# In a step of shared tiles, VectorE adds an earlier tile's output into x before it multiplies by silu, not after

## The chip, the core and the metric

The kernel runs on one core of one Trainium2 chip. The metric is the time of one execution in device microseconds (us). Three runs of the kernel before the change took 618.4, 619.62 and 621.14 us, so the median is 619.62 us.

## What is computed

Four sequences of 1024 tokens, 128 wide, go through a feed-forward block, causal attention, and the same feed-forward block again, each behind a layer norm and added to x:

```python
x = x + 0.5 * ffn(layernorm(x))
x = x + attention(layernorm(x))          # one head of 128, causal, per sequence
x = x + 0.5 * ffn(layernorm(x))

def ffn(x):                               # 1024 tokens of one sequence here: a "unit"
    gates = sigmoid of the two best of 8 router scores, 0 elsewhere
    routed = sum over experts e of (silu(g_e x @ w_in_e) * (g_e x @ w_swiglu_e)) @ w_out_e
    shared = (silu(x @ w_in_sh.T) * (x @ w_swiglu_sh.T)) @ w_out_sh.T
    return shared + routed
```

## The kernel before

Each of the two feed-forward passes over the four sequences is a **unit**: units 0 to 3 are the first pass, 4 to 7 the second. A unit has 8 shared tiles of 128 tokens (the dense FFN of all tokens) and 23 expert tiles of 128 rows (tokens sorted by expert). The order of all 248 tiles is written out by hand: shared 0 and 1, experts 0 and 1, shared 2, experts 2, shared 3, and so on; experts 6 and 7 and last the shared tiles of units 6 and 7.

Tiles run through a software pipeline, one **step** per tile. In step i every engine runs four slots in the order LOW, PRODUCTS, RESULTS, TURN:

- PRODUCTS: TensorE makes the two first products of tile i (lines 787 to 789; for a shared tile six matmuls of 256 columns), ScalarE takes silu of one half (line 714), and VectorE multiplies silu by the other half (line 1230, called the product below; `wide` for a shared tile, `hid` for an expert tile).
- RESULTS: TensorE makes the output y of tile g = i - 3 (line 931) into the one PSUM tile `ps_y`. For a shared tile VectorE adds half of y into x (line 1238, called the add below) and counts `shared_added`; for an expert tile ScalarE copies y out (line 722). TensorE begins y of a tile only when `ps_y` of the tile before has been read: for a shared tile it waits for `shared_added`, that is for the add.
- TURN: transposes of gathered rows and of `hid`, and the low half of the rows on VectorE (line 1033).

TensorE begins the first products of tile i when the product of tile i - 2 is done, and y of a shared tile when the products of its pair are.

Between the slots a program written out by hand puts **side parts**: layer norm and routing of a later unit, the combine, the projections of the attention. All engines walk the same list in the same order, and each executes its own share of it in order. VectorE's routing parts that matter here, in their order, are `scores` (lines 1105, 1108), `top` (1112), `top_at` (1117), `expert`, `onehot`, `member` (1138), which TensorE's rank matmuls (834) wait for, then `count_i` (1151), `gate` (1147), which starts two multiplications on GpSimd (590), `tiles_i` (1154), `tiles_f` (1157), `tiles_end` (a scan, 1160), `rank`, `picked`, `slot` (1200) and `owner`. In the first run `ln` (1091) of unit 1 is normalised on VectorE for transposes on TensorE (813).

The list is cut into five runs of tiles, 0 to 69, 70 to 100, 101 to 131, 132 to 162 and 163 to 247. The first has 16 shared tiles at its head and 8 at its end, the next three have 8 at their ends, the last has 16 at its end. In the three steps behind the last tile of a run there are adds but no products; the attention of a sequence (score matmuls 975, transposes 987, products with v 999) begins between those steps.

Of the kernel before, what the change touches and what calls it, by code (L numbers as in the profile page):

```python
# [28 lines left out]
UNITS = 4  # L29
S = 1024  # L30
T = S // P
# [19 lines left out]
ALU = mybir.AluOpType  # L51
# [15 lines left out]
SHARED, EXPERT = "shared", "expert"  # L67
# [3 lines left out]
LOW, PRODUCTS, RESULTS, TURN = range(SLOTS)  # L71
RESULTS_LAG = 3
# [28 lines left out]
def make_tiles():  # L101


    shared = [[(u, SHARED, t) for t in range(T)] for u in range(LAST + 1)]
    routed = [[(u, EXPERT, j) for j in range(SLOT_TILES)] for u in range(LAST + 1)]
    tiles = []
    order = [shared[0], shared[1], routed[0], routed[1], shared[2]]
    for u in range(2, LAST - 1):
        order += [routed[u], shared[u + 1]] if u + 1 < LAST - 1 else [routed[u]]
    for part in order:  # L110
        tiles += part
    return tiles + routed[LAST - 1] + routed[LAST] + shared[LAST - 1] + shared[LAST]


TILES = make_tiles()


def expert_no(g):

    u, kind, j = TILES[g]  # L120
    return u * SLOT_TILES + j
# [6 lines left out]
def shared_no(g):  # L128

    u, kind, j = TILES[g]  # L130
    return u * T + j
# [6 lines left out]
def pair_end(n):  # L138
    return tile_of_shared(n | 1)
# [108 lines left out]
def build(nc, x_d, wqkv_d, bqkv_d, router_d, win_sh_d, wout_sh_d, wsw_sh_d, win_d, wsw_d, wout_d, out_d):  # L248
# [5 lines left out]
    with ExitStack() as ctx:  # L254
        def sb(name, shape, dt=F32):
            return ctx.enter_context(nc.sbuf_tensor(name, shape, dt))

        def sem(name):
            return ctx.enter_context(nc.semaphore(name))


        x = sb("x", [P, UNITS * T, D])
# [96 lines left out]
        y_ps, y_done, shared_added = sem("y_ps"), sem("y_done"), sem("shared_added")  # L359
# [51 lines left out]
        ps_y = ps[:, Y_BANK, 0:D]  # L411
# [7 lines left out]
        def turn_bank(n, c0, c1):  # L419
            return ps[:, TURN_BANK + n % 2, c0:c1]  # L420

        def rows_of(g):

            n = ROWS_TURN[g] % TURNED_BUFS
            return rowsT_hi[:, n, :], rowsT_lo[:, n, :]
# [593 lines left out]
        def _(dve):  # L1019
# [11 lines left out]
            def low(out, whole, high):  # L1031

                return nc.vector.tensor_tensor(out, whole, high.bitcast(F32), ALU.subtract)  # L1033
# [182 lines left out]
                nc.vector.tensor_tensor(to, to, got[:, :, k, :], ALU.add).then_inc(combined, 1)  # L1216

            def step(i, slot, g0, g1):
                if slot == PRODUCTS and g0 <= i < g1:
                    dve.wait_ge(silu_done, i + 1)  # L1220
                    if TILES[i][1] == SHARED:
                        n = shared_no(i)
                        to = wide[:, n % WIDE_BUFS, :]
                        if n >= WIDE_BUFS:
                            dve.wait_ge(y_ps, pair_end(n - WIDE_BUFS) + 1)
                    else:
                        to = hid[:, i % 2, :]
                        if i >= 2 and TILES[i - 2][1] == EXPERT:
                            dve.wait_ge(turned_ps, HIDDEN_TURN[i - 2] + 1)
                    nc.vector.tensor_tensor(to, silu[:, i % 2, :], ps[:, MID_BANK + i % 2, F:2 * F], ALU.mult  # L1230
                                            ).then_inc(hid_done, 1)
                g = i - RESULTS_LAG
                if g0 <= g < g1:
                    u, kind, j = TILES[g]
                    to = x[:, (u % UNITS) * T + j % T, :]
                    if kind == SHARED and slot == RESULTS:
                        dve.wait_ge(y_ps, g + 1)
                        nc.vector.scalar_tensor_tensor(to, ps_y, 0.5, to, ALU.mult, ALU.add).then_inc(shared_added, 1)  # L1238
                if slot == TURN and (i, g0) in TURN_OF_STEP:
                    n = TURN_OF_STEP[i, g0]  # L1240
                    _, new = TURNS[n]
                    if new is not None:
                        dve.wait_ge(rowsT_hi_done, expert_no(new) + 1)
                        hi, lo = rows_of(new)
                        low(lo, turn_bank(n, F, F + P), hi).then_inc(rowsT_lo_done, 1)
# [19 lines left out]
            for s in PROGRAM:  # L1265
                if s[0] == SETUP_LOW:
                    setup_low()
                elif s[0] == WEIGHTS:
                    weights_part(s[3])
                elif s[0] == ROUTE:  # L1270
                    route_part(*s[1:])
                elif s[0] == ATTN_IN:
                    attn_in_part(*s[1:])
                elif s[0] == COMBINE:
                    combine_part(s[1], s[3])
                elif s[0] == STEP:
                    step(*s[1:])
                elif s[0] == ATTN:
                    attn(*s[1:])
# [21 lines left out]
```

## Time and profile before

| | |
|---|---|
| profiled execution | 617.47 us |
| its span, first to last instruction | 615.7 us |
| median of three runs | 619.62 us |
| TensorE matmul busy | 531.8 us (86%) |
| TensorE weight load busy | 450.1 us (73%) |
| VectorE busy | 358.6 us (58%) |
| ScalarE busy | 343.8 us (56%) |
| GpSimd busy | 292.1 us (47%) |
| granted TensorE clock, mean | 0.95 |
| the chain that ended last, by engine | PE 61%, DVE 13%, issue 9%, POOL 7%, DMA 5%, ACT 3% |

In the profile PE is TensorE, PEld its weight loads, DVE VectorE, ACT ScalarE, POOL GpSimd. The busy shares are averages over stages in which different engines set the pace; the chain says which one does so where.

### The profile page before, as it was taken

The page shows a single profiled execution, that of the slowest core. Times are in us where ns is not written, and L with a number is a line of the kernel's source. Part 1 is how long each engine was busy: PE and PEld are TensorE (multiplying, and loading weights), DVE is VectorE, ACT ScalarE, POOL GpSimd, SP SyncE. Part 2 cuts the span into 40 slices and gives each one's busy share as a digit, 9 for nine tenths or more (in the row PEclk, how much of TensorE's full clock was granted, in tenths as well). Part 3 has the DMA queues.
Part 4 walks back from the last instruction along what each step waited for, and adds up shares of the span by engine and source line. Part 5 has one row for each costly group of instructions (what it writes and reads, how often), then busy time and mean ns, then how long its engine had stood idle before and what let it go on. Part 6 is the DMA issues. An engine that isn't in the chain of part 4 may idle for free.

```text
span 615.7 us, 11892 instructions
## 1 busy us (share of the span) xinstructions
PE 531.8 (86%) x3497; PEld 450.1 (73%) x3497; DVE 358.6 (58%) x1423; ACT 343.8 (56%) x1040; POOL 292.1 (47%) x291
## 2 busy tenths in 40 slices
PE   2568897996999899789999798998798979999992
PEld 2467786875867789667879667888577868987991
DVE  4578857665534764654754746655646574445463
ACT  3134564763655677335677255874255757887730
POOL 1068642178877410277510377500677027747254
PEclk9978998997999999979899899999799999999996
DMA  8911220523331220311220322223112124364243
GB/s 233 313 59 48 91 70 24 155 70 102 94 84 52 70 83 2 81 48 52 75 81 2 87 54 66 67 64 78 31 52 69 59 83 135 85 188 122 75 127 92
DMA packets 76557, 52.69 MB, mean 86 GB/s; under 512 B 5968, under 2 KB 72400, under 8 KB 76496
## 3 DMA queue, kind: packets, MB, share of 16 engines
q1 hardware_dynamic: 68304, 35.14, 20.0%
q0 software_dynamic: 8192, 16.79, 9.3%
q8 instruction: 31, 0.51, 0.4%
q14 instruction: 30, 0.25, 0.1%
HBM read 26.35 MB, written 25.56 MB: 84 GB/s over the span
## 4 chain that ended last, share of the span: by engine, by line
PE 61%; DVE 13%; issue 9%; POOL 7%; DMA 5%; ACT 3%; SPq 1%; POOLq 0%; ACTq 0%; DVEq 0%
PE ps L931 13%; PE ps L787 7%; PE ps L788 6%; PE ps L789 6%; PE ps L975 5%; PE ps L952 5%; POOL gath L601 5%; PE ps L999 4%; PE ps L987 3%; PE ps L947 3%; POOL slots L579 3%; PE ps L856 2%; DMA xs<-slots 2%; DVE tiles_f L1157 2%; PE ps L813 2%
## 5 line engine op out<-in xcount | busy, mean ns | idle before, releaser
L714 ACT ACTIVATE silu<-ps 128x256 f32<-128x256 f32 x248 | 95.9, 387 | 118.1 <-PE ps L789 117.1
L601 POOL DMA_INDIRECT gath<-slot_out,slot x128 | 122.7, 959 | 78.9 <-issue 58.6
L579 POOL DMA_INDIRECT slots<-xg,slot x128 | 127.1, 993 | 45.6 <-issue 37.8
L931 PEld LDWEIGHTS ps<-weights_out,hidT 128*128 128x128 f32 x736 | 109.5, 194 | 22.5 <-issue 9.5
L931 PE MATMUL ps<-weights_out,hidT 128*128 x736 | 117.2, 283 | 1.1 <-DVE x L1238 0.6
L590 POOL TENSOR_TENSOR xg<-ln,gate 128x1024 f32<-128x1024 f32 x16 | 30.0, 1895 | 171.2 <-DVE gate L1147 147.8
L787 PE MATMUL ps<-weights,rowsT_hi 128*128 x184 | 92.4, 502 | 11.0 <-DVE rowsT_lo L1033 10.6
L1230 DVE TENSOR_TENSOR hid<-silu,ps 128x256 f32<-128x256 f32 x184 | 76.9, 418 | 42.6 <-ACT silu L714 41.3
L1033 DVE TENSOR_TENSOR rowsT_lo<-ps,rowsT_hi 128x128 fp32r<-128x128 f32 x184 | 53.2, 289 | 74.1 <-ACT rowsT_hi L736 73.3
L734 ACT COPY hidT<-ps 128x256 f32<-128x256 f32 x184 | 69.0, 375 | 24.3 <-PE ps L952 19.1
L952 PE MATMUL ps<-ident,hid 128*128 128x128 f32 x368 | 71.9, 278 | 4.4 <-DVE hid L1230 4.4
L788 PE MATMUL ps<-weights,rowsT_lo 128*128 x184 | 74.0, 402 | 0.0
L789 PE MATMUL ps<-weights,rowsT_hi 128*128 x184 | 73.8, 401 | 0.0
L722 ACT ACTIVATE yb<-ps 128x128 f32<-128x128 f32 x184 | 51.4, 279 | 28.2 <-PE ps L931 21.9
L931 PE MATMUL ps<-weights_out,wide 128*128 128x128 f32 x256 | 46.7, 310 | 16.0 <-DVE x L1238 15.5
L736 ACT CAST rowsT_hi<-ps 128x128 fp32r<-128x128 f32 x184 | 50.7, 275 | 14.0 <-PE ps L947 14.0
L931 PEld LDWEIGHTS ps<-weights_out,wide 128*128 128x128 f32 x256 | 38.0, 212 | 23.2 <-DVE x L1238 17.2
L947 PE MATMUL ps<-ident,xs 128*128 128x128 f32 x184 | 51.2, 278 | 2.8 <-DMA xs<-slots 2.7
L1230 DVE TENSOR_TENSOR wide<-silu,ps 128x256 f32<-128x256 f32 x64 | 26.8, 419 | 45.9 <-ACT silu L714 27.9
L952 PEld LDWEIGHTS ps<-ident,hid 128*128 128x128 f32 x368 | 46.4, 143 | 7.5 <-DVE hid L1230 6.1
L787 PEld LDWEIGHTS ps<-weights,rowsT_hi 128*128 128x128 f32 x184 | 35.7, 194 | 18.1 <-issue 17.4
L787 PE MATMUL ps<-lnT_hi,weights 128*128 128x256 f32 x128 | 44.6, 348 | 3.4 <-DVE wide L1230 3.4
(117 smaller groups left out, 971.2 us busy)
## 6 DMA issues: line engine op xcount, KB each, us to landing
xs<-slots SPq DMA_DIRECT2D x40, 256.0 KB
slot_out<-yb SPq DMA_DIRECT2D x8, 768.0 KB, 4.5
slot_out<-yb SPq DMA_DIRECT2D x8, 704.0 KB, 4.5
x<-in_L_attn_x SPq DMA_DIRECT2D x4, 512.0 KB, 6.5
slots<-yb SPq DMA_DIRECT2D x4, 512.0 KB, 6.5
slots<-xg,slot POOLq DMA_INDIRECT x128
gath<-slot_out,slot POOLq DMA_INDIRECT x128, 2.5
out<-x SPq DMA_DIRECT2D x8, 256.0 KB
```

Of the source, the lines that this page charges most:

```text
L579: nc.gpsimd.indirect_dma_start(out=slots_d[u % 2][:, :], out_offset=bass.IndirectOffsetOnAxis(ap=slots[u % 3][:, k, t:t + 1], axis=0), in_ ...
L601: nc.gpsimd.indirect_dma_start(out=gath[:, u % 2, t, k, :], out_offset=None, in_=y_d[u % 2][:, :], in_offset=bass.IndirectOffsetOnAxis(ap= ...
L714: nc.scalar.activation(silu[:, i % 2, :], ps[:, MID_BANK + i % 2, 0:F], ACT.Silu).then_inc(silu_done, 1)
L734: nc.scalar.copy(hidT[:, n % TURNED_BUFS, :], turn_bank(n, 0, F)).then_inc(hidT_done, 1)
L787: nc.tensor.matmul(out, w_hi, m_hi, start=start, stop=False)
L788: nc.tensor.matmul(out, w_lo, m_hi, start=False, stop=False)
L789: return nc.tensor.matmul(out, w_hi, m_lo, start=False, stop=stop)
L931: last = nc.tensor.matmul(ps_y, hidden_of(g, c), out_weights_of(g, c), start=c == 0, stop=c == FC - 1)
L947: last = nc.tensor.transpose(ps[:, TURN_BANK + n % 2, F:F + P], xs[q % XS_BUFS][:, j % CHUNK, :], ident[:])
L952: last = nc.tensor.transpose(ps[:, TURN_BANK + n % 2, c * P:(c + 1) * P], hid[:, hidden % 2, c * P:(c + 1) * P], ident[:])
L1033: return nc.vector.tensor_tensor(out, whole, high.bitcast(F32), ALU.subtract)
L1230: nc.vector.tensor_tensor(to, silu[:, i % 2, :], ps[:, MID_BANK + i % 2, F:2 * F], ALU.mult).then_inc(hid_done, 1)
```

## The change

In the slot PRODUCTS of step i VectorE first waits for y of tile i - 3, if that is a shared tile, and adds it into x; only then does it wait for silu of tile i and form the product. Before, it formed the product in PRODUCTS, ran the side parts that stand behind this slot, and added in RESULTS. No instruction is added or taken away; 64 adds move. They pass the product (in 49 steps; 15 have none) and the side parts that stand between the two slots. TensorE, ScalarE, GpSimd and the DMA queues keep their programs.

```diff
             def step(i, slot, g0, g1):
+                g = i - RESULTS_LAG
+                if slot == PRODUCTS and g0 <= g < g1 and TILES[g][1] == SHARED:
+                    u, _, j = TILES[g]
+                    to = x[:, u % UNITS * T + j, :]
+                    dve.wait_ge(y_ps, g + 1)
+                    nc.vector.scalar_tensor_tensor(to, ps_y, 0.5, to, ALU.mult, ALU.add).then_inc(shared_added, 1)
                 if slot == PRODUCTS and g0 <= i < g1:
                     dve.wait_ge(silu_done, i + 1)
...
                     nc.vector.tensor_tensor(to, silu[:, i % 2, :], ps[:, MID_BANK + i % 2, F:2 * F], ALU.mult
                                             ).then_inc(hid_done, 1)
-                g = i - RESULTS_LAG
-                if g0 <= g < g1:
-                    u, kind, j = TILES[g]
-                    to = x[:, (u % UNITS) * T + j % T, :]
-                    if kind == SHARED and slot == RESULTS:
-                        dve.wait_ge(y_ps, g + 1)
-                        nc.vector.scalar_tensor_tensor(to, ps_y, 0.5, to, ALU.mult, ALU.add).then_inc(shared_added, 1)
```

## Rows read from the trace of the kernel before

**Rows 1.** Line 1238 (the add): durations min/median/max, and TensorE's total wait, times.

```profile
L1238 DVE SCALAR_TENSOR_TENSOR x<-ps,x x64: 257/284/292, 38.2 to 605.7; 128x128 f32<-128x128 f32 x64
...
  PE ps L931: 16.1, 17
```

**Rows 2.** Timeline, closing stretch: start, duration, engine, line, operation [idle before <- releaser].

```profile
593.06 0.62 PE L931 MATMUL ps<-weights_out,wide 128*128 128x128 f32 x4
593.68 0.42 DVE L1230 TENSOR_TENSOR wide<-silu,ps 128x256 f32<-128x256 f32 x1 [0.77 <-ACT silu L714]
594.01 0.28 DVE L1238 SCALAR_TENSOR_TENSOR x<-ps,x 128x128 f32<-128x128 f32 x1
594.35 0.52 PEld L931 LDWEIGHTS ps<-weights_out,wide 128*128 128x128 f32 x4 [0.16 <-DVE x L1238]
```

**Rows 3.** The chain that ended last, end of the kernel: start, duration, what.

```profile
609.09 2.47 DMA gath<-slot_out,slot
```

**Rows 4.** Timeline, steps 3 and 4 of the first run.

```profile
38.49 1.22 PE L931 MATMUL ps<-weights_out,wide 128*128 128x128 f32 x4 [0.68 <-DVE x L1238]
...
38.95 0.33 DVE L1091 TENSOR_SCALAR ln<-x,mv,rstd 128x128 f32<-128x128 f32 x1
...
39.51 1.06 PE L813 MATMUL ps<-ident,ln 128*128 128x128 f32 x4
39.75 0.29 DVE L1238 SCALAR_TENSOR_TENSOR x<-ps,x 128x128 f32<-128x128 f32 x1 [0.47 <-PE ps L931]
```

**Rows 5.** Timeline, steps 12 to 19 of the first run.

```profile
59.14 3.75 POOL L590 TENSOR_TENSOR xg<-ln,gate 128x1024 f32<-128x1024 f32 x2
...
61.18 1.74 DVE L1160 TENSOR_TENSOR_SCAN tiles_end<-ones_e,tiles_f 128x8 f32<-128x8 f32 x1
...
63.28 0.33 PE L947 MATMUL ps<-ident,xs 128*128 128x128 f32 x1 [1.25 <-DMA xs<-slots]
...
64.17 0.28 DVE L1033 TENSOR_TENSOR rowsT_lo<-ps,rowsT_hi 128x128 fp32r<-128x128 f32 x1
...
64.70 0.49 PE L787 MATMUL ps<-weights,rowsT_hi 128*128 x1
...
71.08 0.71 PE L931 MATMUL ps<-weights_out,hidT 128*128 x4 [0.61 <-DVE x L1238]
```

**Rows 6.** Timeline, shared tiles 93 to 100 at the end of the second run.

```profile
251.42 0.28 DVE L1238 SCALAR_TENSOR_TENSOR x<-ps,x 128x128 f32<-128x128 f32 x1
...
255.04 0.22 DVE L1138 TENSOR_TENSOR member<-onehot 128x64 bf16<-128x64 f32 x1
255.18 0.28 DVE L1238 SCALAR_TENSOR_TENSOR x<-ps,x 128x128 f32<-128x128 f32 x1
255.32 0.20 PE L834 MATMUL ps<-member,before 128*128 128x64 bf16 x1 [0.84 <-DVE member L1138]
...
257.87 0.17 DVE L1147 TENSOR_TENSOR gate<-gate_silu,gate_fix 128x16 f32<-128x16 f32 x1
...
258.12 3.75 POOL L590 TENSOR_TENSOR xg<-ln,gate 128x1024 f32<-128x1024 f32 x2 [35.82 <-DVE gate L1147]
...
260.16 1.74 DVE L1157 CAST tiles_f<-tiles_i 128x8 f32<-128x8 int32 x1
...
260.29 0.71 PE L931 MATMUL ps<-weights_out,wide 128*128 128x128 f32 x4 [1.76 <-DVE x L1238]
...
263.91 1.19 PE L975 MATMUL ps<-qkT 128*128 128x256 f32 x2 [0.37 <-DVE slot L1200]
```

**Rows 7.** Timeline, the same stretch at the end of the third run.

```profile
345.73 1.05 PE L931 MATMUL ps<-weights_out,wide 128*128 128x128 f32 x4
...
346.39 0.42 DVE L1230 TENSOR_TENSOR wide<-silu,ps 128x256 f32<-128x256 f32 x1 [1.24 <-ACT silu L714]
```

**Rows 8.** Stretches: length, busy (count) of PE, PEld, DVE, ACT, POOL, clock, DMA.

```profile
267.00:290.00 23.00, 22.48 (x140) 17.25 (x140) 9.45 (x25) 11.17 (x26) 17.43 (x19) 0.93 0.19 53
...
356.00:377.00 21.00, 20.20 (x136) 15.89 (x137) 8.89 (x23) 10.50 (x24) 15.82 (x18) 1.00 0.19 54
```

## The prediction

> **What bounds the kernel now.** I read the line of the add first, then the chain that ended last, then the timelines of the five stretches in which shared tiles run. The line says why one would touch the add: an add takes 0.284 us, and TensorE sat idle 16.1 us in 17 places until one had ended [rows 1]. The chain says where idle time of TensorE counts, and it differs by stretch.
>
> At the end of the kernel (tiles 232 to 247) TensorE does wait for the add in every second step: y ends at 593.68, the add begins only behind the product at 594.01, and the next y starts at 594.35, 0.16 late [rows 2]. But the chain that ended last does not run through these tiles: it is GpSimd's gather of the last unit, which lands at 609.09 + 2.47 = 611.56 [rows 3], while the last add begins at 605.7 [rows 1]. Time won there is lost again in front of the final combine.
>
> In the first run the chain lies on GpSimd's first scatter until 63.28, where TensorE has waited 1.25 us for gathered rows [rows 5]. Delays of TensorE before that are hidden up to 1.25 us. Behind it TensorE and VectorE bound it together.
>
> At the ends of the second to fourth runs VectorE is the bound. TensorE waits 0.84 us for `member` [rows 6], then `gate` starts two multiplications on GpSimd; `tiles_f` starts at 260.16 and ends 260.16 + 1.74 = 261.90, right behind GpSimd's end at 258.12 + 3.75 = 261.87; what follows on VectorE leads to `slot`, and the score matmuls at 263.91 waited for that [rows 6]. The waits for the add in this stretch, the 1.76 us at 260.29 included [rows 6], lie beside that line of work.
>
> **The change, part by part.** The instructions stay the same. What changes on VectorE is that an add which has to wait for y now holds up the product and the routing parts behind it, and that an add is 0.2 us of VectorE's time put ahead of whatever stood between (instructions start about 0.2 us behind an add: 255.18 to 255.38 in the same timeline, of which [rows 6] shows the add). No DMA is issued by VectorE and no queue of SP or GpSimd is passed; they feel it through `gate` and `slot` alone.
>
> Closing tiles: per pair of steps the 0.16 us goes [rows 2], some 1 us over 13 steps with products, and I cost it at nothing since the gather covers it by 611.56 - 605.7 = 5.9 us [rows 1, 3]. Were that cover gone, it would be a gain of 1 us.
>
> First run, steps 3 to 13. At step 4 the clock is low, and y of tile 1 takes 1.22 us, to 39.71; the add starts at 39.75 [rows 4]. Now the add of step 3 stands ahead of its product, so y starts 0.32 earlier and ends at 39.39; but VectorE must wait for it before it may form the product and then the `ln` part that ran at 38.95 [rows 4]. Add at 39.43, product 39.64, `ln` 39.97: 1.02 late. The transposes that need it, 39.51 before, come at 40.35: +0.84. I replayed the other steps in the same way, each instruction as long as in the trace. Between the add at 39.75 [rows 4] and the multiplications at 59.14 [rows 5] these are nine more steps. The delay grows wherever an add steps ahead of what TensorE waits for: +1.04 at the second half's transposes, +1.28 at the low half of the layer norm, +1.58 at `member`, +1.92 at `gate`. GpSimd's multiplications, 59.14 before [rows 5], then begin at 61.06 and end at 64.81. The scan began at 61.18 and ended with GpSimd at 62.92, close to 59.14 + 3.75 = 62.89 [rows 5]; now it ends at 64.85. TensorE itself reaches the gathered rows at about 62.4, still ahead of 63.28, so that wait absorbs its share; the shift on VectorE is not absorbed. The low half of the rows of tile 16, 64.17 before, comes at 66.20, and the first products of tile 16, 64.70 before [rows 5], at 66.53: +1.83. Then some comes back. The add of tile 15 now stands ahead of a product and statistics, so y of tile 16 starts at 72.3 where the same shift would have made it 71.08 + 1.83 = 72.9 [rows 5]. I take **+1.3 us** for the first run, from 0 (the wait for rows absorbs all) to +2.0 (nothing comes back).
>
> Tiles 62 to 69: TensorE is busy with projections and waits for an add once ahead of its products, as briefly as in the closing tiles (0.16 [rows 2]): **-0.1 us**.
>
> Ends of the second to fourth runs. Add of tile 93 at 250.98 in place of 251.42 [rows 6], ahead of the product: it no longer fills the pause between two score parts that depend on each other, which costs 0.15 us. The add of tile 95, behind `member` before (255.18 against 255.04 [rows 6]), goes ahead of it: another 0.19. `member`, for which TensorE waits, is 0.34 late. Two steps on, the add waits for y until 257.51, and `gate` comes at 258.24 against 257.87 [rows 6]: **+0.37 us**, carried through GpSimd, `tiles_f` and `slot` to the score matmuls. The fourth run shows the same pattern at its end, **+0.37**. At the end of the third the clock is low: y of tile 96 runs 345.73 to 346.78, and the product did not wait for it at 346.39 [rows 7]; now it stands behind, at 347.36 with the shift of 0.34, and `gate` with it: **+0.68**. Each of the three lies between 0 (if the waits for the add that go make up for it) and +0.7.
>
> In this last part a port shows too: `tiles_f` on 8 columns took 1.74 us beside GpSimd and ended with it [rows 6]. The Trainium skill, SBUF — State Buffer, section "Who interferes with whom", says that whichever of VectorE and GpSimd comes first holds the shared port pair for its whole instruction and the other blocks fully; the trace agrees. By that rule a `tiles_i` that starts after GpSimd's first multiplication has ended would sit out the second, and the routing parts behind it would come about 0.2 us later again; in my replay it starts 0.2 us ahead of that end in the third run, so I add nothing.
>
> Sum: 0 + 1.3 - 0.1 + 0.37 + 0.68 + 0.37 = **+2.6 us**, bounds -0.1 and +4.0. Against the profiled execution that is 617.47 + 2.6 = 620.1. This execution is 2.15 us below the median of the three runs, 619.62. The result will be a median, so I set the sum on that: **622.2 us**, bounds 619.5 to 623.6. A change of 0.5% or 3.1 us is about what a measurement of this kernel can tell from none; the forecast lies just inside.
>
> **The rivals.** One: **the clock tips the other way**. Two attention stretches of the same work differ: 23 us at a granted clock of 0.93 against 21 us at 1.00 [rows 8], part of each at 1.2 GHz in place of 2.4. With the change TensorE waits for `member` in one piece (253.5 to 255.66) where it waited in two, and between y of tiles 98 and 99 for 3 us where it was 1.6, so low clock may begin earlier or last longer. At 1 to 1.5 us for each of three stretches it costs 3 to 4.5 us on top: 622.2 + 3.5 = **625.7**. It decides if the clock falls in the steps ahead of `gate`, as it did in the third run. The Trainium skill, TensorE: Matmul & The Clock Gate, section "What's actually happening", has the gate fall to half rate when TensorE idles; the rows agree that the stretches with long waits are those at the lower mean.
>
> Two, on the other side: **the waits for the add lie on the path after all**. TensorE waited 16.1 us for adds [rows 1]. If the routing line has slack that I don't see, the earlier y and the earlier first scores count, and a fifth of that comes back: 619.62 - 3.2 = **616.4**. For it speaks the size of the waits; against it that the score matmuls at 263.91 waited for `slot` [rows 6], not for an add. It decides if `member` and `gate` aren't later.
>
> Three: **the first run is hidden**, and only the ends of runs count: 619.62 + 1.4 - 0.1 = **620.9**. For it speaks the wait of 1.25 us at 63.28, against it that VectorE, not TensorE, carries the delay past it.
>
> **How the numbers follow.** The forecast gets 0.52, the clock rival 0.22, the hidden first run 0.12, the gain 0.14. The range for 8 in 10 leaves out half of the gain and about half of the clock rival: 617.5 to 626. Slower by over 0.5% (above 622.7): most of the clock rival and a fifth of the forecast, 0.32; faster by over 0.5% (below 616.5): over half of the gain, 0.08; within: 0.60.
>
> **What would show it.** Right: in the closing tiles the 0.16 us waits are gone and the last gather lands as late after the last expert tile as before; the transposes of step 4 wait for `ln`; GpSimd's second multiplications (59.14 before) begin near 61; TensorE's wait for `member` grows from 0.84 at the three run ends, and the add stands ahead of `member`. Wrong: first products of tile 16 near 64.7; `gate` no later relative to the first y of tile 93; or stretches of attention whose length changed by more than the 0.4 to 0.7 us that I carry into them.

## The result, and the profile after

The changed kernel takes 622.25 us (median of 11 runs, 619.74 to 624.61). The kernel before, run beside it, takes 618.40 us (11 runs, 614.87 to 621.14). The ratio is 1.0065, 95% interval 1.004 to 1.009: **about 4.0 us slower**, and the interval lies clear of 1. The forecast of 622.2 us stands almost on the measured time, but that is luck in part: it was +2.6 us on a base of 619.62 us, and against the base measured beside it the change costs +4.0 us. Ratios here and below leave out runs over 1.5% above the fastest of their kernel; that is a single run, one of e6.

The profiled executions span 621.1 us after and 615.7 us before. The difference of 5.4 us can be laid out along the kernel. Each length runs between two starts in the timeline of TensorE:

| stretch | before | after | difference |
|---|---|---|---|
| start to y of tile 93 (first run, start of the second) | 250.33 | 252.21 | +1.88 |
| y of tile 93 to the score matmuls behind `slot`, end of the second run | 13.58 | 14.81 | +1.23 |
| the same at the end of the third run | 13.83 | 15.10 | +1.27 |
| the same at the end of the fourth run | 13.60 | 15.03 | +1.43 |
| from those score matmuls to the next end, two stretches with an attention each | 75.52 + 73.02 | 73.97 + 73.88 | -0.69 |
| from the last of them to the end of the span | 175.82 | 176.10 | +0.28 |

These are single executions, and some of the lengths differ between executions of one program (see the last section).

First the line of the add in the changed kernel, which answers to [rows 1]: what VectorE waited for ahead of the add, then who waited for the add (total us, times). Behind it stands what VectorE waited for ahead of the add in the kernel before.

```profile
L1224 DVE SCALAR_TENSOR_TENSOR x<-ps,x x64: 257/291/292, 37.9 to 608.5; 128x128 f32<-128x128 f32 x64
its engine sat idle before it (us, times) until:
  PE ps L931: 44.4, 42
who waited for it (us, times):
  PE ps L931: 13.7, 16
```

```profile
its engine sat idle before it (us, times) until:
  PE ps L931: 8.4, 10
```

TensorE's wait for the add went from 16.1 to 13.7 us. VectorE now stands idle for 44.4 us with an add at the head of its queue, where it was 8.4 us. The change did what it says, and this is its price: 42 waits in front of the product and the routing parts, where there were 10.

**Closing tiles**, against [rows 2] and [rows 3]: timeline of the changed kernel, then its chain.

```profile
591.92 0.29 DVE L1224 SCALAR_TENSOR_TENSOR x<-ps,x 128x128 f32<-128x128 f32 x1 [0.54 <-PE ps L931]
592.13 0.41 DVE L1236 TENSOR_TENSOR wide<-silu,ps 128x256 f32<-128x256 f32 x1
592.32 0.53 PEld L931 LDWEIGHTS ps<-weights_out,wide 128*128 128x128 f32 x4
```

```profile
614.35 2.57 DMA gath<-slot_out,slot
```

The waits of 0.16 us are gone. The last add starts at 608.5 and the last gather lands at 614.35 + 2.57 = 616.92, so 8.4 us lie between them, where 5.9 lay before. The adds won 2.5 us, and the gather took all of it.

**Steps 4 to 6 of the first run**, against [rows 4]: timeline, then the clock of 42 to 49 us (length; busy time and count of PE, PEld, DVE, ACT, POOL; clock, of which 1.00 is 2.4 GHz and 0.50 is 1.2 GHz; DMA share; GB/s).

```profile
39.44 0.29 DVE L1224 SCALAR_TENSOR_TENSOR x<-ps,x 128x128 f32<-128x128 f32 x1 [0.73 <-PE ps L931]
...
39.98 0.60 DVE L1091 TENSOR_SCALAR ln<-x,mv,rstd 128x128 f32<-128x128 f32 x2
...
40.55 1.09 PE L813 MATMUL ps<-ident,ln 128*128 128x128 f32 x4 [1.15 <-issue]
...
42.72 1.00 PE L931 MATMUL ps<-weights_out,wide 128*128 128x128 f32 x4
43.75 0.29 DVE L1224 SCALAR_TENSOR_TENSOR x<-ps,x 128x128 f32<-128x128 f32 x1 [2.58 <-PE ps L931]
```

```profile
42.00:49.00 7.00, 5.99 (x37) 5.62 (x36) 2.96 (x8) 2.76 (x6) 5.17 (x7) 0.74 0.17 56
```

The add is at 39.44 (worked out: 39.43), `ln` at 39.98 (39.97), the transposes at 40.55 (40.35). But y of tile 2, 0.64 us long before, is now 1.00 us: TensorE is still at 1.2 GHz. The same window of the kernel before had a clock of 1.00 and 51 matmuls in place of 0.74 and 37:

```profile
42.00:49.00 7.00, 6.09 (x51) 5.67 (x50) 5.12 (x12) 3.93 (x10) 5.44 (x6) 1.00 0.15 49
```

**Steps 12 to 16**, against [rows 5]:

```profile
58.54 0.21 DVE L1138 TENSOR_TENSOR member<-onehot 128x64 bf16<-128x64 f32 x1
...
61.65 3.75 POOL L590 TENSOR_TENSOR xg<-ln,gate 128x1024 f32<-128x1024 f32 x2 [3.04 <-DVE gate L1147]
...
63.68 0.33 PE L947 MATMUL ps<-ident,xs 128*128 128x128 f32 x1 [0.75 <-DMA xs<-slots]
...
66.80 0.28 DVE L1033 TENSOR_TENSOR rowsT_lo<-ps,rowsT_hi 128x128 fp32r<-128x128 f32 x1
...
67.30 0.69 PE L787 MATMUL ps<-weights,rowsT_hi 128*128 x1 [0.39 <-issue]
```

The wait for gathered rows only shrinks from 1.25 to 0.75 us; `rowsT_lo` is 2.63 us later than before, the first products of tile 16 are 2.60 us later.

**End of the second run**, against [rows 6]:

```profile
252.21 0.61 PE L931 MATMUL ps<-weights_out,wide 128*128 128x128 f32 x4
...
256.88 0.28 DVE L1224 SCALAR_TENSOR_TENSOR x<-ps,x 128x128 f32<-128x128 f32 x1
257.41 0.21 DVE L1138 TENSOR_TENSOR member<-onehot 128x64 bf16<-128x64 f32 x1
257.68 0.20 PE L834 MATMUL ps<-member,before 128*128 128x64 bf16 x1 [2.05 <-DVE member L1138]
...
259.15 1.06 PE L931 MATMUL ps<-weights_out,wide 128*128 128x128 f32 x4
260.25 0.29 DVE L1224 SCALAR_TENSOR_TENSOR x<-ps,x 128x128 f32<-128x128 f32 x1 [2.04 <-PE ps L931]
...
260.98 0.18 DVE L1147 TENSOR_TENSOR gate<-gate_silu,gate_fix 128x16 f32<-128x16 f32 x1
...
265.76 1.19 PE L931 MATMUL ps<-weights_out,wide 128*128 128x128 f32 x4 [2.16 <-DVE x L1224]
...
267.02 1.19 PE L975 MATMUL ps<-qkT 128*128 128x256 f32 x2
```

An add now stands ahead of `member`, and TensorE waits 2.05 us for `member` where it waited 0.84. Right behind that wait y of tile 96 takes 1.06 us (0.61 before): the clock has fallen. So it is at the other two ends (1.05 and 1.06 us). The next add waits for this slow y, and `gate` waits behind it: 260.98 - 252.21 = 8.77 us after y of tile 93, where it was 257.87 - 250.33 = 7.54. So +1.23, not +0.37.

### The profile page after: what moved, and what is told of

Read it like the earlier page. It is cut to its first block, busy times and chain, and to the rows that moved or that the text cites. A ratio compares the mean times of both kernels' runs of the same rounds, so it can differ in the third digit from the quotient of the medians.

```text
span 621.1 us, 11892 instructions
## 1 busy us (share of the span) xinstructions
PE 532.1 (86%) x3497; PEld 452.6 (73%) x3497; DVE 358.0 (58%) x1423; ACT 343.6 (55%) x1040; POOL 291.3 (47%) x291
## 4 chain that ended last, share of the span: by engine, by line
PE 65%; DVE 14%; issue 8%; POOL 5%; DMA 3%; ACT 3%; SPq 1%; POOLq 0%; ACTq 0%; DVEq 0%
PE ps L931 14%; PE ps L787 8%; PE ps L788 7%; PE ps L789 7%; PE ps L975 5%; PE ps L952 5%; POOL gath L601 5%; PE ps L999 4%; PE ps L987 3%; PE ps L947 3%; PE ps L856 2%; PE ps L813 2%; DVE tiles_f L1157 2%; DVE x L1216 1%; DVE top_at L1117 1%
## 5 line engine op out<-in xcount | busy, mean ns | idle before, releaser
L579 POOL DMA_INDIRECT slots<-xg,slot x128 | 125.8, 983 | 45.7 <-issue 37.8
L931 PE MATMUL ps<-weights_out,wide 128*128 128x128 f32 x256 | 48.2, 319 | 13.7 <-DVE x L1224 13.7
L931 PEld LDWEIGHTS ps<-weights_out,wide 128*128 128x128 f32 x256 | 41.8, 229 | 17.8 <-DVE x L1224 9.0
L1224 DVE SCALAR_TENSOR_TENSOR x<-ps,x 128x128 f32<-128x128 f32 x64 | 18.3, 287 | 44.4 <-PE ps L931 44.4
```

What stands on the lines that cost most here:

```text
L579: nc.gpsimd.indirect_dma_start(out=slots_d[u % 2][:, :], out_offset=bass.IndirectOffsetOnAxis(ap=slots[u % 3][:, k, t:t + 1], axis=0), in_ ...
L931: last = nc.tensor.matmul(ps_y, hidden_of(g, c), out_weights_of(g, c), start=c == 0, stop=c == FC - 1)
```

## The experiments

The theory after the traces: the closing tiles cost nothing; the first run and the three ends cost about 2 us each; in both, an add that waits for y delays what TensorE waits for, and the longer wait of TensorE keeps its clock low or lowers it, which makes the delay longer. The rivals: the order alone does it; or the place ahead of the product is harmless and only the place ahead of the side parts costs.

**Each part alone.** In all kernels below, a function of the tile number says where its add stands. `add` is the wait and the instruction of the change, and `has_add` says that the step has one.

```diff
+def add_place(g):
+    return "first" if g >= 232 else "results"
...
+                if slot == PRODUCTS and has_add and add_place(g) == "first":
+                    add(g)
                 if slot == PRODUCTS and g0 <= i < g1:
...
+                if slot == PRODUCTS and has_add and add_place(g) == "behind":
+                    add(g)
+                if slot == RESULTS and has_add and add_place(g) == "results":
+                    add(g)
```

> The add goes ahead of the product only in the closing tiles 232 to 247; everywhere else it stays behind the side parts. If the last gather covers these tiles (my theory), the time is that of before within 0.5 us, although steps there shrink from 1.27 us on average to 1.15 and the last add ends over 1 us earlier after the first shared product. If the waits for the add lay on the path (rival), it is 1 to 1.5 us faster than before.

Measured: 618.85 against 618.91 us, ratio 1.0013 (0.999 to 1.0036). The last add starts at 603.9 and the last gather lands at 609.76 + 2.57 = 612.33, again 8.4 us apart: won, and hidden.

```diff
+    return "first" if g < 16 else "results"
```

> The add goes ahead of the product only for the 16 shared tiles at the head of the first run. My theory: the order on VectorE delays the routing of unit 1, and about 2.0 us stay by tile 36, as in the trace of the changed kernel, so +2.0 us or a ratio of 1.003. Rival (the wait for gathered rows at 63 us absorbs it): 0 us.

Measured: 620.48 against 618.91, ratio 1.0031 (1.0013 to 1.0049): 0.31% or 1.9 us.

```diff
+    return "first" if 93 <= g < 163 else "results"
```

> The add goes ahead of the product only for the shared tiles at the ends of the second, third and fourth run. If the order alone costs (0.34 us at member, 0.37 at gate, each time), +1.1 us. If the longer wait for member also lets TensorE's clock fall ahead of gate, gate is 1.0 to 1.5 us late each time and the sum, after what the attention gives back, is +2 to +3.5 us. If neither counts, 0.

Measured: 620.78 against 618.91, ratio 1.0035 (1.0014 to 1.0056): 2.2 us. Head and ends together, 0.31% + 0.35%, give the 0.65% of the whole change. The ends' lengths are 14.82, 15.07 and 14.99 us, those of the changed kernel within 0.04.

```diff
+    return "first" if 1 <= g <= 3 else "results"
```

> The add goes ahead of the product only in steps 4 to 6 of the first run (tiles 1 to 3), where it stands ahead of ln and the low halves that TensorE waits for. If the cost at the head of the first run comes from these waits, nearly all of its +1.9 us is here: ratio 1.002 to 1.003. If it comes from the later steps (top, member, gate), 1.000.

Measured: 621.20 against 618.95, ratio 1.0032 (1.001 to 1.0053), as much as e2 cost, from three adds. The same window as above, in this kernel:

```profile
42.00:49.00 7.00, 5.98 (x30) 5.72 (x29) 2.07 (x5) 1.87 (x5) 5.18 (x6) 0.50 0.15 49
```

TensorE runs the whole window at 1.2 GHz. One execution of a head says little by itself, so here are all of them: y of tile 93 starts at 250.13 to 251.83 in the six profiled kernels whose head is that of before (mean 250.73), and at 252.05 to 255.19 in the five with the add first in steps 4 to 6 (mean 253.54). The two sets don't overlap; the means are 2.8 us apart, where the times of e2 and e7 give 1.9 and 2.0 us. The clock goes with it: from 42 to 49 us it is 0.84 to 1.00 in the six, and 0.50 to 0.74 in the five, of which the profiled execution of the changed kernel is the mildest.

**The add behind the product, ahead of the side parts.**

```diff
+    return "behind"
```

> The add goes directly behind the product in all steps, ahead of the side parts that stand between the two slots; the product no longer waits for y. If the held-up product costs the time, this is as before (0 us). If what costs is that the add, with its wait for y, stands ahead of the side parts (ln, low halves, member), it is as slow as the changed kernel, +3 to +5 us.

Measured: 619.47 against 618.91, ratio 1.0011 (0.9987 to 1.0035), not to be told from none. By its time this is what was expected if the held-up product costs. The traces divide it differently. The ends take 14.06, 14.07 and 14.06 us, some 0.5 us longer than before (timeline, end of the second run; lines 838 and 935 are lines 834 and 931 of the other listings):

```profile
256.35 0.20 PE L838 MATMUL ps<-member,before 128*128 128x64 bf16 x1 [1.72 <-DVE member L1142]
...
257.57 0.61 PE L935 MATMUL ps<-weights_out,wide 128*128 128x128 f32 x4
```

TensorE waits 1.72 us for `member`, but y of tile 96 still takes 0.61 us, and so it does at all three ends. So the side parts that an add passes cost about 0.5 us per end by order alone, with nothing added on TensorE; the fall of the clock ahead of `gate` came where the add passed the product too, and the wait was 2.05 us. The kernel's y of tile 93 starts at 250.91, among those with an unchanged head; in this one execution the head pays nothing once the product stands ahead of the add.

**Is it order or clock?** Constant transposes, whose results are not used, fill TensorE's waits at the three ends.

```diff
+            def filler(n):
+                for k in range(n):
+                    nc.tensor.transpose(ps[:, TURN_BANK + 1, F + P:F + 2 * P], ident[:], ident[:])
...
+                if what == "rank" and 4 <= u <= 6:
+                    filler(RANK_FILL)
...
+                if slot == RESULTS and g1 in (101, 132, 163) and i in (g1, g1 + 1):
+                    filler(LATE_FILL)
```

First the changed order with 14 of them ahead of the rank matmuls and none later:

> The changed kernel, with 14 transposes of a constant ahead of the rank matmuls at the ends of the second, third and fourth run; TensorE waits 2.05 us for member there and they fill some 1.5 us of it. Their result is not used. If the fall of TensorE's clock between member and gate is part of the cost (the first products of tile 100 at twice the spacing), the clock stays up, gate comes 0.5 us after where before had it (counted from the first shared y) in place of 1.2, and the time is 1 to 2 us below the changed kernel's: ratio to before near 1.003 to 1.005. If the order on VectorE alone costs, the time is that of the changed kernel, ratio 1.0065, or above where the transposes get in the way.

Measured: 624.21 against 618.95, ratio 1.0088 (1.007 to 1.0107). This missed what was expected of it. The ends did shrink as worked out, to 14.11, 14.34 and 14.10 us, but the next wait took the clock down instead (timeline, end of the second run; line 988 is line 975 of the other listings):

```profile
266.08 0.76 PE L944 MATMUL ps<-weights_out,wide 128*128 128x128 f32 x4 [3.02 <-DVE x L1235]
267.34 1.19 PE L988 MATMUL ps<-qkT 128*128 128x256 f32 x2 [0.50 <-DVE slot L1213]
...
270.44 1.65 PE L988 MATMUL ps<-qkT 128*128 128x384 f32 x2 [0.38 <-DVE x L1235]
```

Then the order of before with 5 transposes ahead of the rank matmuls and 10 ahead of each of two later y:

> The kernel before, with transposes of a constant in TensorE's waits at the same three run ends: 5 ahead of the rank matmuls (0.84 us wait) and 10 ahead of y of the last-but-two and last-but-one tile (1.76 and 1.57 us waits). Results not used. If low clock at the start of the attention costs time in the kernel before too, the score matmuls that took 1.19 and 1.65 us run at full clock and the time falls by 1 to 3 us in all three stretches, ratio 0.995 to 0.998. If not, 1.000, or slower by what the transposes add.

Timeline, end of the second run:

```profile
250.57 0.61 PE L944 MATMUL ps<-weights_out,wide 128*128 128x128 f32 x4
...
258.11 0.17 DVE L1160 TENSOR_TENSOR gate<-gate_silu,gate_fix 128x16 f32<-128x16 f32 x1
...
264.15 0.67 PE L988 MATMUL ps<-qkT 128*128 128x256 f32 x2 [0.37 <-DVE slot L1213]
...
266.71 0.91 PE L988 MATMUL ps<-qkT 128*128 128x384 f32 x2 [0.38 <-DVE x L1235]
```

Measured: **613.62 against 618.95, ratio 0.991 (0.9889 to 0.9931)**, the only kernel here that is clearly faster than both. Its twelve runs reach from 609.69 to 621.11 us, the slowest at a mean clock of 0.953, so the transposes don't hold the clock up in every execution. `gate` comes 7.54 us after y of tile 93, as in the kernel before; the score matmuls take 0.67 and 0.91 us where they took 1.19 and 1.65.

Then both long waits filled in the changed order, 14 ahead of the rank matmuls, 4 and 20 ahead of the two later y; in e8 with the add first for all tiles, in e9 at the three ends alone.

```diff
-RANK_FILL, LATE_FILL = 14, 0
+RANK_FILL, LATE_FILL = 14, (4, 20)
```

> The changed order for all 64 tiles, with constant transposes on TensorE in both of its long waits at the ends of the second to fourth runs: 14 ahead of the rank matmuls (as in e5) and, new, 4 ahead of y of the last tile but two and 20 ahead of y of the last but one, where e5 still waited 3.0 us. Their results are not used. Theory A (the changed order lengthens the way to `gate` by about 0.5 us per end, and the rest of what the ends cost is the clock that falls in the longer waits): the clock stays up into the attention as in e6, whose score matmuls took 0.67 and 0.91 us, and the time is that of e6 plus the first run's 1.9 plus 3 x 0.5: 613.6 + 3.4 = 617.0, ratio near 0.997. Theory B (the ends' cost is order alone, and the transposes can't give it back in the changed order, as e5 may be read): near e5, 624 us, ratio 1.008.

> As e8, but the add stands first only for tiles 93 to 162, as in e3; the first run and the closing tiles keep the order of before. Theory A: e6 plus 3 x 0.5, 615.1 us, ratio 0.994; `gate` about 8.1 us after the first y of tile 93 in place of 8.8. Theory B: near e3, 620.8 us, ratio 1.0035, or above it by the transposes' own time. The difference to e8 is the first run's share of the change on a kernel whose clock stays up at the ends: 1.9 us if e2 was right.

Measured: e8 618.68 against 618.42, ratio 1.0008 (0.9989 to 1.0027); e9 616.76 against 618.42, ratio 0.9977 (0.9955 to 1.0). Both lie between what the two theories gave. Against e5 the second filling won 0.8%, so theory B falls as it stood; but e9 is 0.67% behind e6, where order alone should be 0.3%. The difference of e8 and e9, 0.31% or 1.9 us, agrees with the head's cost in e2 and e7, though tiles 62 to 69 and the closing tiles differ between them too. In e9 TensorE still waited 0.84 to 1.07 us for a later y, and at two ends the clock fell behind that. So the waits were filled to the brim, 18 and 4 and 28:

```diff
-RANK_FILL, LATE_FILL = 14, (4, 20)
+RANK_FILL, LATE_FILL = 18, (4, 28)
```

> As e9 (add first only for tiles 93 to 162), with more constant transposes in the two waits: 18 in place of 14 ahead of the rank matmuls, 28 in place of 20 ahead of y of the last tile but one. In e9 `gate` came 8.08 us after the first y of tile 93 (7.54 in e6, 8.77 in the changed kernel), but TensorE still waited 0.84 to 1.07 us for that y at each end, and in the second and third run the clock fell after it (third score matmul 1.65 us in place of 0.91). Theory A (order costs about 0.55 us per end, the rest is clock): the waits shrink to some 0.2 us, the clock stays up at more of the three ends, and the time goes from 616.8 towards 615.1, ratio 0.994 to 0.996. Theory B (what e9 lost against e6, 0.67% or 4.1 us, is order alone): no change against e9, ratio 0.998, although the score matmuls run at full clock.

Timeline, end of the second run:

```profile
251.28 0.61 PE L944 MATMUL ps<-weights_out,wide 128*128 128x128 f32 x4
...
254.54 2.13 PE L803 MATMUL ps<-ident 128*128 128x128 f32 x18
...
259.34 0.18 DVE L1160 TENSOR_TENSOR gate<-gate_silu,gate_fix 128x16 f32<-128x16 f32 x1
...
264.13 0.68 PE L944 MATMUL ps<-weights_out,wide 128*128 128x128 f32 x4
...
265.39 0.67 PE L988 MATMUL ps<-qkT 128*128 128x256 f32 x2 [0.58 <-DVE slot L1213]
...
267.95 0.91 PE L988 MATMUL ps<-qkT 128*128 128x384 f32 x2 [0.38 <-DVE x L1235]
```

Measured: 617.15 against 618.45, ratio 0.9975 (0.995 to 1.0001). By time it is inconclusive, with runs from 611.8 to 620.19 us: the ratio stands at what theory B gave (0.998), and its interval takes in what theory A gave. The trace says more: the filled waits are down to 0.20 us or nothing, at the first two ends the score matmuls run at full clock (at the third the clock fell behind the first of them, as it did in e6), and `gate` still comes 259.34 - 251.28 = 8.06 us after y of tile 93, not 7.54. What is left of the +1.23 at full clock is +0.52. The lengths of all ends, and of the stretches behind them:

| kernel | end of 2nd run | 3rd | 4th | from there to the next end | |
|---|---|---|---|---|---|
| before | 13.58 | 13.83 | 13.60 | 75.52 | 73.02 |
| e6 (order of before, filled) | 13.58 | 13.57 | 13.60 | 72.46 | 72.46 |
| changed | 14.81 | 15.10 | 15.03 | 73.97 | 73.88 |
| e3 (ends alone) | 14.82 | 15.07 | 14.99 | 73.95 | 73.86 |
| e4 (behind the product) | 14.06 | 14.07 | 14.06 | 74.95 | 74.83 |
| e9 (changed ends, filled) | 14.13 | 14.35 | 14.11 | 73.67 | 75.01 |
| e10 (changed ends, filled up) | 14.11 | 14.34 | 14.12 | 72.51 | 72.48 |

From e6 to e10 the ends grow by 0.53, 0.77 and 0.52 us: that is order, 1.8 us in all. From e10 to the changed kernel, whose y of tile 96 runs at half the clock, they grow by another 0.70, 0.76 and 0.91 us, 2.4 in all: that is clock. e4, whose clock held there without any filling, is longer than e6 by 0.48, 0.50 and 0.46 us, close to the order's share. The profiled spans of e6 and e10, 611.6 and 614.2 us, differ by these 1.8 us and by 0.7 us in their heads, whose programs are the same.

## Why the prediction was right or wrong

**Closing tiles, 0: right.** The adds gained more than the 1 us worked out (2.5 us), and the gather covers it, as e1 shows by itself.

**First run, +1.3 (0 to +2.0): the mechanism was right, the term too small.** It measured +1.9 us in e2, 2.0 in e7 and 1.9 between e8 and e9, at the upper end of the stated range. The replay of step 4 fits to 0.01 us at the add and at `ln`, and to 0.2 us at the transposes. It took each instruction as long as in the trace of before, and that is the step that failed: in steps 5 and 6 TensorE ran in part at 1.2 GHz where it had reached 2.4 (clock 0.74 in place of 1.00 from 42 to 49 us, and 0.50 in the other four kernels with this head), y of tile 2 grew from 0.64 to 1.00 us, and the next add waited for it. So `member` came 58.54 - 55.18 = 3.36 late where +1.58 was worked out, and the multiplications 2.51 where it was +1.92. Behind tile 16 some came back in this execution, 2.60 us at its first products to 1.88 at y of tile 93, near the 0.5 us that I took; in e2 nothing came back (4.58 us later than before at the first products, 4.86 at y of tile 93), so that agreement is weak. The prediction spread the cost over steps 3 to 13; e7 shows that three adds are enough for all of it that was measured.

**Tiles 62 to 69, -0.1:** not tried by itself.

**Ends of the second to fourth runs, +0.37 + 0.68 + 0.37 = 1.42: the order term was nearly right, the clock was left out of it.** Order measures 0.53, 0.77 and 0.52 us. The larger value at the third end came out by luck: the reason given was low clock, and it is there at full clock too. In e10 the product there starts 345.66 - 345.23 = 0.43 us behind the add, at the other two ends 0.21; what holds it, no row shows. On top came 2.4 us of clock, so that the three ends are 3.93 us longer in the trace. Not all of that reaches the end of the kernel: with the ends alone changed (e3) 2.2 us were left (0.9 to 3.5). Part is given back in the stretches behind the ends, since there too the clock is low for a while in the kernel before: at the second run's end its fourth score group took 1.50 us, that of the changed kernel 1.02. In the two profiles these stretches are together 0.7 us shorter, the first by 1.55 and the second longer by 0.86. One pair of executions is a weak base for that: in the four profiled kernels with the ends of before the two stretches together take 148.54 to 150.24 us (mean 149.35), in the changed kernel and e3 147.85 and 147.81. By these means 1.5 us come back, and 2.4 of the 3.9 stay, as the time of e3 has it.

**The rivals.** The clock rival (625.7) names the right mechanism and the right place, the wait for `member`; I gave it as an alternative, and it came as an addition at under its price of 1 to 1.5 us per end (0.70 to 0.91), part of it given back. Of the two stretches that it compared, only the one at 0.93 ran in part at 1.2 GHz; the other's clock was 1.00. The gain by waits on the path is refuted: TensorE did wait 2.4 us less for adds, and each end became longer. The hidden first run is refuted by e2 and e7. **The chances:** "within 0.5%" had 0.60 and "slower" 0.32; the measured +0.65% is slower. The sum had been made right at that border with two terms that could only grow when the clock falls. Of the signs named ahead, those of being right came, but the last gather lands 27.31 us behind the last expert tile (616.92 - 589.61) in place of 26.66; and one of being wrong came as well: the attention stretches changed by 1.55 and 0.86 us, more than the 0.4 to 0.7 us carried into them.

The Trainium skill, PSUM — Partial Sum Buffer, section "Engine vs sequencer instructions", calls VectorE's queue strict FIFO; the 44.4 us of idle time ahead of the add, with product and `gate` behind it, agree. The Trainium skill, TensorE: Matmul & The Clock Gate, section "What's actually happening", has activity release the throttle; e6, whose only addition is activity in the waits, agrees with its 0.91 us in place of 1.65 for the same score matmuls.

**What stays open.** By their ratios e9 and e10 lie some 0.65% behind e6, of which order explains 0.3%. In the one profiled execution of e10 order explains all but the head's 0.7 us. How often the clock falls at an end in the other runs, whose times reach from 611.8 to 620.19 us, no profile here shows. The length of a wait does not settle it alone: in the kernel before, y of tile 96 took 1.05 us at the end of the third run behind the same wait of 0.84 us that left it at 0.61 at the other two ends. And what part of the first run's 1.9 us is order and what part clock was not taken apart by a kernel of its own; the clocks of 42 to 49 us show only that the two go together.

## What to carry to other kernels

On an engine that works in order, an instruction that waits for another engine's last result should not stand ahead of work that the other engine will wait for next; moving it forward shortens one wait and puts all work behind it under that wait. When a replay makes TensorE wait longer somewhere, don't keep the durations of the old trace behind that wait: price it once at full and once at half clock. And where TensorE has to wait for a chain on another engine, look first at its clock behind the wait: cheap matmuls in the wait gained more here (5.3 us) than either order of the adds could.

## What the runs showed of the hardware that I had not expected

How much of this kernel's time is clock behind short waits: those that e6 fills are 0.73 to 1.76 us long in the kernel before. Filling them raised the mean granted clock from 0.950 to 0.970 in the profiled executions and took 0.9% off the time; the two stretches behind the ends fell to 72.46 us each, from 75.52 and 73.02.

The same program can differ there from one execution to another. The kernel e1 is that of before up to tile 232; its two stretches took 74.45 and 75.79 us, the second 2.8 us longer than in the profile of before. The spread of the kernel before, 614.87 to 621.14 us, is larger still, so a single profile of this kernel says nothing on 1 or 2 us in all. The lengths of the ends do: in the changed kernel and e3 they agree within 0.04 us.

As in the kernel before, `tiles_f` ended with GpSimd's multiplications in the changed kernel: it started at 263.19 and took 1.82 us for its 8 columns, to 265.01, and they ended at 261.23 + 3.75 = 264.98.
